# Four groups of rows per dense unit in a four-stage graph network, with the edge mask loaded per pair of blocks and another slot order in the transformer round

## The edit

1. A dense unit is four groups (2048 rows) in place of two, so 48 full units and a last partial one in place of 97 and one. `h_in`, `agg_in`, `res_in`, `total`, `t1`, `t2`, `sq`, `h_out` and the small statistics have four buffers in place of two. The PSUM banks (`ht_bank`, `o_bank`) and `h_t` stay at two, so a unit runs its TensorE part in two halves: groups 2 and 3 at the start of their own unit, groups 0 and 1 of the next unit after them. The per-group semaphores of the engine-to-engine stages become one semaphore a stage.
2. The new buffers lie where the mask of all edges lay. The mask is loaded for one pair at a time, 1024 bytes to all 128 partitions, in every round, into two slots.
3. In the transformer round the order of slots on TensorE, ScalarE and VectorE is another.

```diff
-UNIT = 2 * GROUP
+SG = 4
+UNIT = SG * GROUP
...
-        h_in, agg_in, res_in = sb2("h_in", [P, RPP, P]), sb2("agg_in", [P, RPP, P]), sb2("res_in", [P, RPP, P])
+        h_in, agg_in, res_in, total, t2, h_out = (group_tiles(n) for n in ("h_in", "agg_in", "res_in", "total", "t2", "h_out"))
...
+                def load_keep(i, r=r, kind=kind):
...
+                    sp.dma_start(keep_two[:, slot:slot + 2 * BLOCK] if isinstance(i, int) else keep_two[:, bass.ds(slot, 2 * BLOCK)],
+                                 pair.to_broadcast([P, 2 * BLOCK])).then_inc(keep_in[0], 16)
...
 # TensorE, transformer round
                 def tr_pair(i, r=r):
                     more = not (isinstance(i, int) and i == PAIRS - 1)
+                    tr_front(i, 1)
+                    rows_out(i, 0, r)
                     tr_score(i, 1)
-                    rows_out(i, 0, r)
                     tr_values(i, 1)
                     if more:
                         tr_front(i + 1, 0)
-                        tr_score(i + 1, 0)
                     rows_out(i, 1, r)
                     if more:
+                        tr_score(i + 1, 0)
                         tr_values(i + 1, 0)
-                        tr_front(i + 1, 1)
...
 # TensorE, dense unit
-                        pe.wait_ge(sum_ready[s], sum_ready.at(r, u))
-                        pe.matmul(o_bank[s][0:p, :], ones_parts[:, 0:p], b_parts[:, r, :].unsqueeze(1).to_broadcast([3, RPP, P]),
+                        pe.wait_ge(sum_ready[s], sum_ready.at(r, u + 1, s - 2))
+                        pe.matmul(bank[0:p, :], ones_parts[:, 0:p], b_parts[:, r, :].unsqueeze(1).to_broadcast([3, RPP, P]),
...
                 def unit(u, r=r, tail=tail):
-                    if not isinstance(u, int) or u + 1 <= UNITS:
-                        front(u + 1)
+                    front(u, 2)
+                    ahead = not isinstance(u, int) or u + 1 <= UNITS
+                    if ahead:
+                        front(u + 1, 0)
...
 # ScalarE, dense unit
                 def unit(u, r=r, tail=tail, h_to=h_to):
                     ahead = not isinstance(u, int) or u + 1 <= UNITS
-                    if ahead and tail != "gat":
-                        front(u + 1)
+
+                    def halfway(s):
+                        if s == 2 and ahead:
+                            front(u + 1, 0)
+
+                    front(u, 2)
+                    if tail == "relu_ln":
+                        halfway(2)
                     if tail in ("norm", "norm_ln"):
-                        for s in range(2):
+                        for s in range(SG):
                             p = width(u, s)
-                            act.wait_ge(sum_ready[s], sum_ready.at(r, u + 1))
+                            halfway(s)
+                            act.wait_ge(sum_ready[s], sum_ready.at(r, u + 1, s))
...
 # VectorE, transformer round
-                    st = Steps(dve, edge_steps, base, per if more else per - 4, i, per)
+                def tr_pair(i, r=r, base=esteps, per=eper):
+                    st = Steps(dve, edge_steps, base, per, i)
+                    tr_maxima(i, 0, st)
+                    tr_sums(i, 0, st)
+                    tr_product(i, 1)
+                    rows_done(i, 0, st)
                     tr_maxima(i, 1, st)
-                    rows_done(i, 0, st)
                     tr_sums(i, 1, st)
-                    if more:
+                    if not (isinstance(i, int) and i == PAIRS - 1):
                         tr_product(i + 1, 0)
-                        tr_maxima(i + 1, 0, st)
                     rows_done(i, 1, st)
-                    if more:
-                        tr_sums(i + 1, 0, st)
-                        tr_product(i + 1, 1)
                     st.end()
...
 # VectorE, dense unit: every loop over groups
-                    for s in range(2):
+                    for s in range(SG):
```

More of the change, by code:

```diff
@@ L55, in __init__ @@
         self.sems, self.rounds, self.per_round, self.step = sems, rounds, per_round, step
+        self.ahead = 1 if step == 1 else 0
         Stage.every.append(self)
@@ L59, in __getitem__, with earlier, __init__, at @@
         return self.sems[slot]
+    def earlier(self, r):
+        return len([x for x in self.rounds if x < r]) * self.per_round
     def at(self, r, n):
-        before = len([x for x in self.rounds if x < r]) * self.per_round
-        return (n + before) * self.step + (self.step == 1)
+        return (n + self.earlier(r)) * self.step + self.ahead
+class GroupStage(Stage):
+    def __init__(self, sems, rounds, per_round):
+        super().__init__(sems, rounds, per_round)
+        self.ahead = SG
+    def __getitem__(self, s):
+        return self.sems[0]
+    def at(self, r, n, s):
+        return (n + self.earlier(r)) * SG + (s + 1)
 def gnn_kernel(nc, io, out):
@@ L140, in unit_stage, with group_stage @@
         def unit_stage(name, rounds, step=1):
-            return Stage([sem(f"{name}{k}") for k in range(2)], rounds, UNITS + 1, step)
+            return Stage([sem(f"{name}{k}") for k in range(SG)], rounds, UNITS + 1, step)
+        def group_stage(name, rounds):
+            return GroupStage([sem(name)], rounds, UNITS + 1)
         keep_dram = [nc.dram_tensor(f"keep_dram{t}", [EPAD], U8).ap() for t in range(2)]
@@ L245, in gnn_kernel, with group_tiles @@
         den_inv = sb2("den_inv", [P, 2, CPB * HEADS])
-        h_in, agg_in, res_in = sb2("h_in", [P, RPP, P]), sb2("agg_in", [P, RPP, P]), sb2("res_in", [P, RPP, P])
-        h_t = sb2("h_t", [P, RPP, P])
[L249 to L254, removed]
+        keep_at = [0]
+        def group_tiles(name):
+            tiles = sb2(name, [P, RPP, P])
+            for k in range(2, SG):
+                at = keep_at[0]
+                keep_at[0] += 4 * GROUP
+                assert keep_at[0] <= EPAD
+                tiles.append(keep[:, at:at + 4 * GROUP].bitcast(F32).rearrange("p (j f) -> p j f", j=RPP))
+            return tiles
+        h_in, agg_in, res_in, total, t2, h_out = (group_tiles(n) for n in ("h_in", "agg_in", "res_in", "total", "t2", "h_out"))
+        h_t = sb2("h_t", [P, RPP, P])
+        t1 = [zeros[:, k * GROUP:(k + 1) * GROUP].rearrange("p (j f) -> p j f", j=RPP) for k in range(SG)]
+        sq = [t[:].rearrange("p (j f) -> p j f", j=RPP) for t in (*gsrc_t, *wt_bc)]
+        small, small2 = ([sb(f"{n}{s}", [P, 6, RPP]) for s in range(SG)] for n in ("small", "small2"))
         spark = sb("spark", [1, 2])
-        st6, mv = sb2("st6", [P, RPP, 6]), sb2("mv", [P, RPP, 2])
+        st6, mv = ([sb(f"{n}{s}", [P, RPP, c]) for s in range(SG)] for n, c in (("st6", 6), ("mv", 2)))
+        keep_two = sb("keep_two", [P, 4 * BLOCK], U8)
         pe_bank = [ctx.enter_context(nc.psum_tensor(f"edge_bank{k}", [P, BLOCK], F32)) for k in range(4)]
@@ L366, in width @@
         def width(u, s):
-            return TAILP if isinstance(u, int) and u == UNITS and s == 1 else P
+            return TAILP if isinstance(u, int) and u == UNITS and s == SG - 1 else P
         def flat(t, p=P):
@@ L374, in bc_rows, with keep_slot @@
             return t[0:p].unsqueeze(1).to_broadcast([p, RPP, P])
+        def keep_slot(i, q):
+            first = (i & 1) * 2 * BLOCK + q * BLOCK
+            return keep_two[:, first:first + BLOCK] if isinstance(i, int) else keep_two[:, bass.ds(first, BLOCK)]
         def order(r):
@@ L423, in gnn_kernel @@
         LOADS = []
-        keep_loads = [r for r in range(NR) if r == 0 or order(r) != order(r - 1)]
         @block.sync
@@ L488, in _ @@
                 if r > 0:
-                    for s in range(2):
+                    for s in range(SG):
                         sp.wait_ge(stored[s], stored.at(r, 0))
                         sp.sem_inc(sp_turn, 1)
-                if r in keep_loads:
-                    sp.dma_start(keep[:], row(keep_dram[order(r)]).to_broadcast([P, EPAD])).then_inc(keep_in, 16)
+                def load_keep(i, r=r, kind=kind):
+                    read = run_ready if kind == SAGE else sums_ready
+                    if not (isinstance(i, int) and i == 0):
+                        sp.wait_ge(keep_in[0], keep_in.at(r, i))
+                        sp.sem_inc(sp_turn, 1)
+                        for q in range(2):
+                            sp.wait_ge(read[q], read.at(r, i - 1))
+                            sp.sem_inc(sp_turn, 1)
+                    slot = (i & 1) * 2 * BLOCK
+                    pair = keep_dram[order(r)].rearrange("(i e) -> i e", e=2 * BLOCK)[bass.ds(i, 1)]
+                    sp.dma_start(keep_two[:, slot:slot + 2 * BLOCK] if isinstance(i, int) else keep_two[:, bass.ds(slot, 2 * BLOCK)],
+                                 pair.to_broadcast([P, 2 * BLOCK])).then_inc(keep_in[0], 16)
                 def edge_pair(i, r=r, kind=kind):
+                    if not (isinstance(i, int) and i == PAIRS - 1):
+                        load_keep(i + 1)
                     if kind == GAT:
@@ L520, in before_units, with load_h @@
```

(65 more changed lines are left out.)

276 lines of the change are left out of this document (142 added, 134 removed).

## The program it belongs to

```python
def sage(h, W_l, b, W_r):                 # mean over incoming edges
    agg = segment_sum(h[src], dst, N) / max(cnt, 1)
    return agg @ W_l + b + h @ W_r
# L0: two sage rounds, rows divided by their norm, relu         (rounds 0, 1)
# L1: four sage rounds with relu                                (rounds 2 to 5)
# L2: attention by src (softmax over the edges of a node, 4 heads), weighted,
#     relu(num / den + x @ W1.T + b1), layer norm, scale, offset (round 6)
# L3: transformer attention: q = x[dst] Wq, k = x[src] Wk + e, v = x[src] Wv + e,
#     e = edge_attr @ We; softmax per dst; + x @ Wskip; relu;
#     batch norm over all nodes (mean and var over the rows)    (round 7, output pass)
x = layernorm(x + L0(x)); x = layernorm(x + L1(x))
x = layernorm(x + L2(x)); x = layernorm(x + L3(x))
```

## The kernel as it stood

| what | value |
|---|---|
| median of 3 runs | 14845.21 us |
| profiled execution, its own time | 14821.55 us |
| span of the profile | 14819.8 us |
| VectorE busy | 7851.2 us (53%) |
| TensorE busy | 8746.5 us (59%) |
| ScalarE busy | 5110.7 us (34%) |
| GpSimd busy | 7407.0 us (50%) |
| transfer `keep<-keep_dram` in the chain that ended last, from 9260.99 us and from 11820.38 us | 18.35 us and 18.46 us |

### Profiler output for the unedited kernel

One profiled execution on the slowest core, in us unless ns is written; L12 is line 12 of the kernel. 1 busy time (PEld: TensorE's weight loads), 2 busy tenths in 40 slices (PEclk: granted clock), 3 DMA queues, 4 the chain that ended last, 5 costly groups with the idle time before them and its releaser, 6 DMA issues. The chain is left out here.

```text
span 14819.8 us, 222097 instructions
## 1 busy us (share of the span) xinstructions
PE 8746.5 (59%) x39191; PEld 6130.8 (41%) x39290; DVE 7851.2 (53%) x24729; ACT 5110.7 (34%) x12366; POOL 7407.0 (50%) x7460
## 2 busy tenths in 40 slices
PE   2775367544443675675575566444444388888855
PEld 1232245444333454454454455233333244444444
DVE  2775346456663232232222577788888644444467
ACT  0000023244442232232232355455555422222267
POOL 0557676564324766766765763433333265544300
PEclk9996678766665686687786677655555566677766
DMA  6000146444442474474464477333333312333367
GB/s 287 1 3 2 57 155 220 143 140 155 155 153 83 155 238 138 154 237 139 153 228 145 167 240 240 117 112 113 110 108 111 112 47 73 92 111 119 123 217 236
DMA packets 1168750, 2071.12 MB, mean 140 GB/s; under 512 B 283745, under 2 KB 292466, under 8 KB 1155794
## 3 DMA queue, kind: packets, MB, share of 16 engines
q1 hardware_dynamic: 662400, 1128.29, 24.3%
q10 hardware_dynamic: 267958, 563.32, 9.8%
q0 software_dynamic: 238336, 378.92, 8.8%
HBM read 1358.91 MB, written 772.63 MB: 144 GB/s over the span
## 5 line engine op out<-in xcount | busy, mean ns | idle before, releaser
L611 POOL DMA_INDIRECT agg<-y_rows,s_idx x3136 | 3221.2, 1027 | 3150.1 <-DVE s_idx L1341 2110.4
L858 PE MATMUL o_bank<-w_r,h_t 128*128 128x128 f32 x12544 | 2558.7, 367 | 0.0
L858 PEld LDWEIGHTS o_bank<-w_r,h_t 128*128 128x128 f32 x12544 | 2176.7, 261 | 518.8 <-issue 518.0
L855 PE MATMUL o_bank<-b_parts,ones_parts 3*128 3x512 bf16 (+1 forms) x1568 | 763.0, 487 | 2430.1 <-ACT h_t L1007 1519.3
L1510 DVE TENSOR_TENSOR total<-o_bank,agg_in 128x512 f32<-128x512 f32 (+1 forms) x1568 | 1045.0, 686 | 1816.2 <-DMA agg_in<-agg 1651.7
L602 POOL DMA_INDIRECT gath<-node_a,g_idx x1176 | 1126.3, 958 | 1365.9 <-DVE g_idx L1335 658.0
L937 ACT ACTIVATE y_rows<-edge_bank,inv 128x128 f32<-128x128 f32 x2352 | 672.1, 368 | 2316.2 <-DMA agg<-y_rows,s_idx 1470.4
L767 PE MATMUL edge_bank<-w_l,run 128*128 128x128 f32 x4704 | 891.3, 352 | 854.3 <-DVE run L1353 854.3
L1007 ACT ACTIVATE h_t<-ht_bank 128x512 f32<-128x512 f32 (+1 forms) x1568 | 860.1, 591 | 1337.4 <-PE ht_bank L849 974.6
L855 PEld LDWEIGHTS o_bank<-b_parts,ones_parts 3*128 3x128 bf16 (+1 forms) x1568 | 148.0, 94 | 2770.5 <-ACT h_t L1007 1709.9
L849 PE MATMUL ht_bank<-ident,h_in 128*128 128x128 f32 x6272 | 1060.6, 322 | 229.4 <-issue 114.9
(11 more groups left out here) (243 smaller groups left out, 15368.0 us busy)
## 6 DMA issues: line engine op xcount, KB each, us to landing
agg_in<-agg SPq DMA_DIRECT2D x1560, 256.0 KB
node_a<-h_out ACTq DMA_DIRECT2D x780, 256.0 KB
h_in<-node_a SPq DMA_DIRECT2D x780, 256.0 KB
node_x<-h_out ACTq DMA_DIRECT2D x390, 256.0 KB
h_in<-node_x SPq DMA_DIRECT2D x390, 256.0 KB
node_b<-h_out ACTq DMA_DIRECT2D x390, 256.0 KB
h_in<-node_b SPq DMA_DIRECT2D x390, 256.0 KB
agg<-zeros ACTq DMA_DIRECT2D x96, 1024.0 KB
```

The lines of the kernel that those rows point to most:

```text
L611: pool.indirect_dma_start(agg[order(r)], bass.IndirectOffsetOnAxis(s_idx[q][:, k:k + 1], 0), y_rows[q][:, k, :], None, bounds_check=N - 1, ...
L855: pe.matmul(o_bank[s][0:p, :], ones_parts[:, 0:p], b_parts[:, r, :].unsqueeze(1).to_broadcast([3, RPP, P]), start=True, stop=False, skip_g ...
L858: last = pe.matmul(o_bank[s][0:p, j * P:(j + 1) * P], h_t[s][:, j, 0:p], w_r[r][:], start=False, stop=j == RPP - 1, skip_group_check=True)
```

## A guess before measuring

No single engine was taken to bound the kernel; units are chains of hand-overs on which VectorE waits. Gains of 200 + 90 + 60 + 60 + 50 + 100 + 40 = 600 us gave about 14245 us; predicted 14250, range 13850 to 14680.

## Timing with the edit

The edit cost 3.2% of the run time.

The kernel after takes 15297.23 us (median of 8 runs, 15283.62 to 15311.87), the kernel before in the same job 14828.1 us (8 runs, 14814.79 to 14845.81). The ratio is 1.0315, with a 95% interval of 1.0304 to 1.0326: slower by 469 us, where about 600 us less was forecast.

A forecast was written before the change was run, and what follows sets the result against it.

The forecast's parts named there:

- the gain of a unit of four groups: Dense units: four groups pay the wait for ScalarE's square at most once where two units paid twice; net 4 us a unit.
- Round 1: Round 1, no single engine bounding, VectorE busy 1019.75 of 1820 us: less waiting in 49 units gives about 200 us.
- the net of 4 us gained for each of 49 units: Round 1: wait before reductions saved, less a new wait for a just-freed PSUM bank; about 200 us in all.
- The removed wait: Round 1: VectorE's reductions wait for ScalarE's square, 255.3 us idle in 1000 us, 4.1 us a unit over 62 units.
- Rounds 0 and 5: Rounds 0 and 5: same kind of tail as round 1 with less idle time; 90 us gained together.
- Rounds 2 to 4: Rounds 2 to 4: paced by GpSimd and TensorE; 60 us gained for the three.
- Output pass: Output pass: ScalarE busy 487.32 of 655 us; 50 us should be recovered.
- Four store buffers: Output pass: four buffers for stores should recover 50 us.
- Round 6: Round 6: VectorE busy 2072.44 of 2559 us, so little is left to gain; 60 us.
- Transformer round: Transformer round: other TensorE work between keys and score takes most of 46.9 us waiting, perhaps part of 76.9; 100 us gained.
- Mask per pair: Starts of rounds: loading per pair removes two or three 18 us transfers, 40 us; small loads cost nothing.
- The way to the other side: Eight rounds: longer units starve gathers, TensorE's two banks become the chain, 3 us more a unit, near 15100 us; slower 0.08.

## Looking back

### Why the prediction was wrong

About 600 us less was forecast and 469 us more was measured: the term that failed is the gain of a unit of four groups, in which the wait before the additions of groups 2 and 3 was put at next to nothing. The four parts, from differences against the kernel before in each job: the new transformer order takes 227 us off; the mask loaded per pair takes about 45 us more off; with units of two groups both together ran in 14564.28 us, the fastest kernel that was measured. Units of four groups whose copies stand early cost 239 us (14803.33 us), 139 of them in rounds 2 to 4, and the place of the copy of the third and fourth group costs another 494 us (15297.23 us).

**The main cause** is that last part. Four groups share two PSUM banks and two `h_t` buffers, so only the first half of the next unit can be prepared ahead. ScalarE copies the second half at the start of that unit, behind its four normalisations of this one. VectorE adds two groups, waits for copy and matmul, and only then starts the statistics, while ScalarE in turn waits for VectorE: the two engines take turns. In the output pass the gap is 6.84 us a unit; times 49 units it is 335 us, against about 1.2 us for each of 98 units of two before, 119 us (111.9 us of waiting before 92 units' additions): 216 us more. The output pass, which has no edges at all, grew from 644 to 854 us. Two runs show it from both sides. With the copy moved between the second and third normalisation, TensorE's transposes for it moved with it, and nothing about units, buffers or banks changed, the pass took 660 us and the whole 494 us less. With the copy moved behind the normalisations in the kernel before, the pass took 1008 us and the whole 1364 us more (one execution).

- **Round 1, forecast -200 us, measured +132 us.** The step that failed is the net of 4 us gained for each of 49 units. The removed wait was read rightly: VectorE's idle time before the reductions fell from 255.3 to 33.5 us in 1000 us, and from 357 to 51 us over the round. The new one was foreseen as a wait for a bank "that the first two have just freed", and priced at nearly nothing. It measured 8.7 us a unit in that stretch and 390 us over the round. In 42 of 49 units it is not the bank that is late but ScalarE's copy. With the copy early 3.5 us a unit stay, about half of them still in units where the copy comes last, and the round takes 1755 us, 26 us under the kernel before: even then the step had the gain eight times too large.
- **Rounds 0 and 5, forecast -90 us, measured +91 and +190 us.** The same step. Round 0 has no normalisation on ScalarE; there the copy stands behind its squares and square roots and behind the stores, which wait for VectorE's last output of the unit. VectorE's wait before the additions of groups 2 and 3 was 224 us in round 0 and 362 us in round 5, and 148 and 173 us with the copy early. The rounds then take 1215 and 1383 us, still 38 and 71 us over before; why the rest stays was not tested.
- **Rounds 2 to 4, forecast -60 us, measured +109 us.** There is no normalisation in them, and the early copy did not help (1195, 1184 and 1171 us). With units of two groups, the mask per pair and the new order they took 1146, 1136 and 1129 us. So units of four cost 72 us here as the change has them and 139 us with the copy early. In the trace of the kernel with the early copy the transposes of the edges begin 10.1 us after the dense work did, against 8.8 us with units of two. That explains at most what the early copy added; what units of four cost by themselves in these rounds stays open.
- **Output pass, forecast -50 us, measured +210 us.** "Four store buffers" was the wrong resource. What kept the pass at 644 us was that a whole unit was copied ahead; the change halved that.
- **Round 6, forecast -60 us, measured +24 us.** VectorE is busy 2037 of 2584 us; that little was left was right, the sign was not. With units of two groups and the rest of the change the round took 2541 us, so units of four cost 43 us in it.
- **Transformer round, forecast -100 us, measured -237 us with the order alone.** The forecast was that other TensorE work between the keys and the score hides the wait before the score, and perhaps part of the one for the copied features. The named wait did go, from 88 to 11 us over the round, but a new one of 83 us before the product with the keys took its place, and the one for the copied features stayed (124 and 123 us). TensorE's idle time fell by 101 us all the same (2337 - 1863 to 2099 - 1726), since its waits for VectorE's output rows and in the dense unit fell by 78 and 67 us: that the 100 us came out is luck. The size was off by a term that the sum did not have: its busy time fell too, by 137 us (1862.92 to 1725.67 us) for the same matmuls, as the mean granted clock rose from 0.71 to 0.79.
- **Mask per pair, forecast -40 us, measured about -45 us.** Right, as far as the runs can tell (some 40 us to either side), and in its reason: round 0 starts about 20 us earlier, and the two loads of 18 us are gone.
- **The way to the other side** named longer units and two banks as the new chain, at 3 us a unit in all eight rounds, to about 15100 us, and gave slower 0.08. Its own price does not lead there: 3 us for 49 units in eight rounds are 1176 us, which on 14245 us make 15421 us. The kind was half right: the wait is where it was put, before the matmul of the later groups, but in most units of the rounds that grew most it is for the copy and not for the bank. It is far longer than 3 us where ScalarE normalises, and the chance was much too small for a cost that had been named and never priced from the order of ScalarE's instructions.

### What to carry to other kernels

When a unit is widened, count how much of the next unit can be prepared ahead with the buffers that did not grow, and read in each engine's program what stands in front of that preparation. Here sixteen more row buffers gained nothing: with them the place of two 0.76 us copies decided over 494 us. If a unit has more groups than banks, put the copies for its later groups between the long instructions of the unit before, not at its own start; where no long instructions stand in front of them, as in rounds 2 to 4, that gained nothing. And measure it against the smaller unit: units of two groups, with the other two parts of the change, were 239 us faster than the best kernel with four.

### What the runs showed that was not expected

- In the transformer round the reordering was paid back twice. With the order changed alone, its 6880 or so matmuls took 137 us less at a mean granted clock of 0.79 in place of 0.71 (on the scale where 1 is 2.4 GHz and 0.5 is 1.2 GHz), beside the 101 us of waiting saved. The wait that the order was to hide was replaced by another of the same size; the 101 us came from other waits.
- A higher clock brought nothing where VectorE is the busiest engine (2037 of 2584 us): in round 6 the granted clock went from 0.59 before to 0.64 after and TensorE's busy time from 1197 to 1012 us, while the round grew by 24 us.
- A wait can be put down to a transfer that only happens to land at that moment: 107.5 us of idle time in round 3 were put down to mask loads; the one that was followed belonged to the next pair.
